# Spilling every streamed weight block to HBM once as bf16, and loading it from there in the later passes

**Profiler page.** How to read it: one execution, slowest core, us unless ns; L and a number is a source line. 1 busy time by engine, 2 the same in 40 slices (tenths; PEclk the granted TensorE clock), 3 DMA queues, 4 the chain that set the end, 5 groups by cost and what they waited for, 6 DMA issues and landing times.

```text
span 7902.6 us, 44010 instructions; the slowest of 8 cores (7863.7 to 7902.6 us)
## 1 busy us (share of the span) xinstructions
PE 4664.7 (59%) x13976; PEld 1484.5 (19%) x14256; DVE 2122.6 (27%) x2477; ACT 818.6 (10%) x1201; POOL 83.4 (1%) x132
## 2 busy tenths in 40 slices
PE   1365455564657657486677665566556665566655
PEld 1121111111111111111112222222222222222222
DVE  6431444334332332312221121211211111111112
ACT  1000011011201112022130100011000100001000
POOL 0000000000000000000000000000000000000000
PEclk9775655656565557655567888888888898888878
DMA  2012100301030002100014444444444444444444
GB/s 88 32 35 77 56 27 33 108 16 37 21 110 16 16 27 80 61 0 16 27 37 160 160 159 158 155 160 157 159 154 159 155 162 153 155 161 159 157 154 153
DMA packets 134850, 772.88 MB, mean 98 GB/s; under 512 B 17250, under 2 KB 25570, under 8 KB 49122
## 3 DMA queue, kind: packets, MB, share of 16 engines
q1 hardware_dynamic: 126434, 744.89, 28.3%
q0 software_dynamic: 8192, 25.17, 0.8%
HBM read 744.83 MB, written 25.17 MB: 97 GB/s over the span
## 4 chain that ended last, share of the span: by engine, by line
DMA 46%; PE 25%; DVE 22%; issue 4%; ACT 2%; DVEq 1%; ACTq 0%; another core or an unknown queue 0%; SPq 0%; POOL 0%; POOLq 0%
DMA xst<-w 17%; DMA wcbf<-w 16%; PE ps L437 5%; DMA wcbf<-wo 4%; DVE wcbb L673 4%; PE ps L531 4%; PE ps L586 4%; PE ps L579 4%; PE ps L542 3%; DVE ar L705 3%; DVE rowf L459 3%; DVE rowf L601 3%; DMA xtb<-xT 2%; PE ps L277 2%; DMA wcbf<-wv 2%
## 5 line engine op out<-in xcount | busy, mean ns | idle before, releaser
L714 PE MATMUL ps<-ar 128*128 128x512 bf16 x4012 | 1138.5, 444 | 827.3 <-DVEq L125 817.0
L682 PE MATMUL ps<-xnT,wcbb 128*128 128x512 bf16 x4016 | 1105.8, 434 | 605.9 <-DVEq L125 583.0
L714 PEld LDWEIGHTS ps<-ar 128*128 128x128 bf16 x4096 | 435.7, 110 | 1530.1 <-issue 1235.5
L673 DVE CAST wcbb<-wcbf 128x2048 bf16<-128x2048 f32 x256 | 314.1, 1227 | 1377.3 <-DMA wcbf<-w 1344.0
L682 PEld LDWEIGHTS ps<-xnT,wcbb 128*128 128x128 bf16 x4096 | 427.8, 108 | 1284.0 <-issue 998.1
L705 DVE CAST ar<-xst 128x2048 bf16<-128x2048 f32 x256 | 314.1, 1227 | 1289.9 <-DMA xst<-w 1289.9
L560 ACT ACTIVATE ar<-ps,cstS 128x512 bf16<-128x512 f32 x640 | 439.7, 687 | 1174.6 <-PE ps L542 645.0
L437 PE MATMUL ps<-xnT,wcbb 128*128 128x512 bf16 x1003 | 373.1, 549 | 224.7 <-DVEq L125 221.5
L690 ACT ACTIVATE ar<-ps,b0S 128x512 bf16<-128x512 f32 x256 | 175.9, 687 | 3001.4 <-PE ps L682 2961.2
L531 PE MATMUL ps<-ar 128*128 128x512 bf16 x613 | 350.2, 577 | 129.6 <-DVEq L125 114.2
L636 PE MATMUL ps<-ar,wcbb 128*128 128x512 bf16 x1003 | 311.5, 477 | 153.8 <-DVEq L125 147.6
(11 more groups left out here) (83 smaller groups left out, 1982.4 us busy)
## 6 DMA issues: line engine op xcount, KB each, us to landing
wcbf<-w SPq DMA_DIRECT2D x256, 1024.0 KB
xst<-w SPq DMA_DIRECT2D x256, 1024.0 KB
wcbf<-wq SPq DMA_DIRECT2D x64, 1024.0 KB
wcbf<-wo SPq DMA_DIRECT2D x64, 1024.0 KB
xst<-x SPq DMA_DIRECT2D x16, 1024.0 KB
wcbf<-wv SPq DMA_DIRECT2D x64, 256.0 KB
xtb<-xT SPq DMA_DIRECT2D x64, 256.0 KB
outT<-fst POOLq DMA_DIRECT2D x64, 256.0 KB, 4.2
```

The lines of the kernel that those rows point to most:

```text
L673: e.tensor_copy(wcbb[:, slot * 2048:(slot + 1) * 2048], wcbf[:, :])
L682: return e.matmul(bank[:, :], wcbb[:, slot * 2048 + ec * 128: slot * 2048 + (ec + 1) * 128], xnT[:, ec * S + sc * 512: ec * S + sc * 512 + ...
L714: return e.matmul(bank[:, :], ar[:, W1S_O + wslot * 2048 + i * 128: W1S_O + wslot * 2048 + (i + 1) * 128], ar[:, HACT_O + ncb * 512:HACT_O ...
```

**Timings so far.**

| | before |
|---|---|
| time, median of 2 runs | 7899.7 us (7896.18 to 7903.23) |
| the profiled execution: time / span of its slowest core | 7904.14 / 7902.6 us |
| PE busy / DVE busy / ACT busy, share of the span | 59% / 27% / 10% |
| HBM read / written | 744.83 / 25.17 MB |
| chain that ended last: DMA / PE / DVE | 46% / 25% / 22% |
| the largest lines of that chain | DMA `xst<-w` 17%, DMA `wcbf<-w` 16%, PE L437 5% |
| 3000 us of FFN (4900 to 7900): granted PE clock, rate of DMA | 0.85 of full speed, 157 GB/s |
| 1200 us of attention (2700 to 3900): the same | 0.59, 37 GB/s |

**Reference program.**

```python
xn = _layernorm(x)                       # x: [8, 2048, 2048] f32
q, k, v = xn @ Wq.T, xn @ Wk.T, xn @ Wv.T    # 16 query heads, 4 key/value heads, D = 128
q, k = rope(rms_norm(q, q_norm_w), rms_norm(k, k_norm_w))
Rq, Rk = xn @ Wrq.T, xn @ Wrk.T          # 12 heads of rank 32: a low-rank bias
bias = einsum('bhsr,bhtr->bhst', Rq, Rk) # first 4 heads made symmetric, times graph_scale
scores = einsum('bhsd,bhtd->bhst', q, k) / sqrt(128) + bias
out = softmax(causal(scores)) @ v
attn = out.reshape(B, S, E) @ Wo.T
ffn = gelu(xn @ W0.T + bias0) @ W1.T + bias1     # 2048 -> 8192 -> 2048
return x + attn + ffn
```

**Change tried.** A new HBM tensor `wbf` holds 160 weight blocks in bf16 (512 KB each). In the first attention pass the Wq and Wo blocks are loaded in f32 and cast as before, and the bf16 block is also stored to `wbf`; passes 2 to 4 load it from there straight into the bf16 slot, with no cast. All 128 blocks of W0 and W1 are converted during attention: after each head, 1, 2, 3 or 3 blocks (by pass) are loaded through a new queue that ScalarE issues, cast on VectorE and stored by GpSimd's queue. The FFN loads only bf16, into the two slots of `wcbb`, W1 too. The f32 buffer has two slots now, shared by everything that loads f32, `x` among it (`xst` is gone).

```diff
     def dma(q, dst, src, *waits):
-        sem = sLD if q == "sync" else sST
+        sem = {"sync": sLD, "gpsimd": sST, "scalar": sL2}[q]
...
-    wcbf = EC(nc.sbuf_tensor("wcbf", [128, 2048], F32))
+    wcbf = EC(nc.sbuf_tensor("wcbf", [128, 2, 2048], F32))
-    xst = EC(nc.sbuf_tensor("xst", [128, 2048], F32))
...
+    def feed32(src_ap, width=2048, q="sync", *extra):
+        sl = wstate["wfi"] % 2
+        wstate["wfi"] += 1
+        v = dma(q, wcbf[:, sl, 0:width], src_ap, wslot_free[sl], *extra)
+        return sl, v
...
+    def emit_spills(k):
+        for _ in range(k):
+            if spill_i[0] >= len(spill_q):
+                return
+            blk, srcfn = spill_q[spill_i[0]]
+            spill_i[0] += 1
+            fsl, v_w = feed32(srcfn(), 2048, "scalar")
+            bsl = sb_slot[0] % 2
+            sb_slot[0] += 1
+            def f_cast(e, bsl=bsl, fsl=fsl):
+                e.tensor_copy(wcbb[:, bsl * 2048:(bsl + 1) * 2048], wcbf[:, fsl, :])
+            op("vector", f_cast, (sL2, v_w), *wcbb_free_m[bsl])
+            v_cast = flush("vector")
+            wslot_free[fsl] = (sDV, v_cast)
+            WSP[blk] = dma("gpsimd", d_wbf[blk, :, :, :],
+                           wcbb[:, bsl * 2048:(bsl + 1) * 2048], (sDV, v_cast))
+            wcbb_free_m[bsl] = ((sST, WSP[blk]),)
...
-                v_w = dma("sync", wcbf[:, :], d_wq[h, :, :, :], wcbf_free_m)
+                if sc == 0:
+                    fsl, v_w = feed32(d_wq[h, :, :, :])
...
+                    WSP[128 + h] = dma("gpsimd", d_wbf[128 + h, :, :, :],
+                                       wcbb[:, slot * 2048:(slot + 1) * 2048],
+                                       (sDV, v_cast))
+                    mm_w = (sDV, v_cast)
+                else:
+                    v_w = dma("sync", wcbb[:, slot * 2048:(slot + 1) * 2048],
+                              d_wbf[128 + h, :, :, :], *wcbb_free_m[slot],
+                              (sST, WSP[128 + h]))
+                    mm_w = (sLD, v_w)
...
                 av_free[h % 2] = (sDV, flush("vector"))
                 rqs_free = (sPE, sPE.n)
+                emit_spills([1, 2, 3, 3][sc] if S == 2048 else 8)
...
         for j in range(64):
-            v_w = dma("sync", wcbf[:, :], d_w0[j, :, :, :], wcbf_free_b)
             slot = j % 2
-            def f_cast(e, slot=slot):
-                e.tensor_copy(wcbb[:, slot * 2048:(slot + 1) * 2048], wcbf[:, :])
...
+            v_w = dma("sync", wcbb[:, slot * 2048:(slot + 1) * 2048],
+                      d_wbf[j, :, :, :], *wcbb_free_b[slot], (sST, WSP[j]),
+                      (sPE, a_end_pe))
...
-                v_w = dma("sync", xst[:, :], d_w1[eoc, :, q * 16:(q + 1) * 16, :],
-                          xst_free)
-                wslot = (eoc * 4 + q) % 4
...
+                blk = 64 + eoc * 4 + q
+                slot = (eoc * 4 + q) % 2
+                v_w = dma("sync", wcbb[:, slot * 2048:(slot + 1) * 2048],
+                          d_wbf[blk, :, :, :], *wcbb_free_b[slot],
+                          (sST, WSP[blk]))
```

More of the change, by code:

```diff
@@ L63, in build @@
     d_y1sp = nc.dram_tensor("y1sp", [E, S], BF16, kind="Internal").ap()
+    d_wbf = nc.dram_tensor("wbf", [160, 128, NEC, 128], BF16, kind="Internal").ap()
     d_out = nc.dram_tensor("outT", [E, S], F32, kind="ExternalOutput").ap()
@@ L95, in build @@
     sST = Sem("sST")
+    sL2 = Sem("sL2")
     sPE = Sem("sPE")
@@ L98, in build @@
     sDV = Sem("sDV")
-    sems = [sLD, sST, sPE, sAC, sDV]
+    sems = [sLD, sST, sL2, sPE, sAC, sDV]
     def op(eng, fn, *waits):
@@ L154, in build @@
     ps = [EC(nc.psum_tensor("ps%d" % i, [128, 512], F32)) for i in range(8)]
+    wstate = {"wfi": 0}
+    wslot_free = [(sDV, 0), (sDV, 0)]
+    WSP = {}
+    def feed32(src_ap, width=2048, q="sync", *extra):
[3 more added lines that the diff above has]
+        return sl, v
     v0 = dma("sync", cstS[:, :], d_cst[:, :])
@@ L174, in build, with f_red, f_sq @@
     for st in range(NT):
[L175 to L178, removed]
+        xsl, v_x = feed32(d_x[st * 128:(st + 1) * 128, :])
+        def f_red(e, xsl=xsl):
+            e.reduce_sum(lnS[:, 0:1], wcbf[:, xsl, :], axis=AX.X)
         op("vector", f_red, (sLD, v_x))
         v_red = flush("vector")
-        def f_sq(e, st=st):
-            e.activation(ar[:, SQ_O:SQ_O + 2048], xst[:, :], AF.Square,
+        def f_sq(e, xsl=xsl):
+            e.activation(ar[:, SQ_O:SQ_O + 2048], wcbf[:, xsl, :], AF.Square,
                          accum_out=lnS[:, 1:2])
@@ L214, in build, with f_norm @@
         xslot = XN_O + (st % 2) * 2048
-        def f_norm(e, xslot=xslot):
-            e.tensor_scalar(ar[:, xslot:xslot + 2048], xst[:, :],
+        def f_norm(e, xslot=xslot, xsl=xsl):
+            e.tensor_scalar(ar[:, xslot:xslot + 2048], wcbf[:, xsl, :],
                             lnS[:, 7:8], lnS[:, 4:5], ALU.mult, ALU.add)
-        op("vector", f_norm, (sPE, xn_done_pe))
+        op("vector", f_norm, (sPE, xn_done_pe), (sAC, v_sq))
         last_norm_dv = flush("vector")
+        wslot_free[xsl] = (sDV, last_norm_dv)
         evac_dv = {}
@@ L241, in build, with f_foldkc @@
     v_xnT_dv = sDV.n
-    v_c = dma("sync", wcbf[:, 0:S], d_cos[:, :])
-    def f_foldkc(e):
-        e.tensor_scalar(ar[:, TK_O:TK_O + S], wcbf[:, 0:S],
+    csl, v_c = feed32(d_cos[:, :], S)
+    def f_foldkc(e, csl=csl):
+        e.tensor_scalar(ar[:, TK_O:TK_O + S], wcbf[:, csl, 0:S],
                         knwS[:, 0:1], None, ALU.mult)
@@ L248, in build, with f_foldks @@
     v_fkc = flush("vector")
-    v_s = dma("sync", wcbf[:, 0:S], d_sin[:, :], (sDV, v_fkc))
-    def f_foldks(e):
-        e.tensor_scalar(ar[:, TK_O + S:TK_O + 2 * S], wcbf[:, 0:S],
+    wslot_free[csl] = (sDV, v_fkc)
+    ssl, v_s = feed32(d_sin[:, :], S)
+    def f_foldks(e, ssl=ssl):
+        e.tensor_scalar(ar[:, TK_O + S:TK_O + 2 * S], wcbf[:, ssl, 0:S],
                         knwS[:, 1:2], None, ALU.mult)
@@ L254, in build @@
     v_fks = flush("vector")
-    wcbf_free = (sDV, v_fks)
+    wslot_free[ssl] = (sDV, v_fks)
     ps2_free = (sDV, 0)
-    wcbb_free = [(sPE, 0), (sPE, 0)]
+    wcbb_free = [((sPE, 0),), ((sPE, 0),)]
     psum_free = [(sDV, 0), (sDV, 0)]
@@ L264, in build, with f_cast @@
         src = {"k": d_wk, "rq": d_wrq, "rk": d_wrk}[kind]
-        v_w = dma("sync", wcbf[:, :], src[idx, :, :, :], wcbf_free)
+        fsl, v_w = feed32(src[idx, :, :, :])
         slot = it % 2
-        def f_cast(e, slot=slot):
-            e.tensor_copy(wcbb[:, slot * 2048:(slot + 1) * 2048], wcbf[:, :])
-        op("vector", f_cast, (sLD, v_w), wcbb_free[slot])
+        def f_cast(e, slot=slot, fsl=fsl):
+            e.tensor_copy(wcbb[:, slot * 2048:(slot + 1) * 2048], wcbf[:, fsl, :])
+        op("vector", f_cast, (sLD, v_w), *wcbb_free[slot])
         v_cast = flush("vector")
-        wcbf_free = (sDV, v_cast)
+        wslot_free[fsl] = (sDV, v_cast)
         for tc in range(NSC):
@@ L355, in build @@
                 psum_free[par] = (sDV, flush("vector"))
-        wcbb_free[slot] = (sPE, sPE.n)
+        wcbb_free[slot] = ((sPE, sPE.n),)
         it += 1
-    wv_free = wcbf_free
     vps_free = [(sAC, 0), (sAC, 0), (sDV, v_xnT_dv), (sDV, v_xnT_dv)]
@@ L362, in build, with f_cast @@
         for ec in range(NEC):
-            v_w = dma("sync", wcbf[:, 0:512], d_wv[ec * 128:(ec + 1) * 128, :], wv_free)
+            fsl, v_w = feed32(d_wv[ec * 128:(ec + 1) * 128, :], 512)
             slot = ec % 2
-            def f_cast(e, slot=slot):
-                e.tensor_copy(wcbb[:, slot * 2048:slot * 2048 + 512], wcbf[:, 0:512])
-            op("vector", f_cast, (sLD, v_w), wcbb_free[slot])
+            def f_cast(e, slot=slot, fsl=fsl):
+                e.tensor_copy(wcbb[:, slot * 2048:slot * 2048 + 512],
+                              wcbf[:, fsl, 0:512])
+            op("vector", f_cast, (sLD, v_w), *wcbb_free[slot])
             v_cast = flush("vector")
-            wv_free = (sDV, v_cast)
+            wslot_free[fsl] = (sDV, v_cast)
             for j in range(4):
@@ L392, in build @@
     y1_spills = []
-    wcbf_free_m = wv_free
     wcbb_free_m = wcbb_free
@@ L404, in build @@
     pend_end = None
+    spill_q = []
+    for j in range(64):
+        spill_q.append((j, lambda j=j: d_w0[j, :, :, :]))
+    for eoc in range(16):
+        for qq in range(4):
+            spill_q.append((64 + eoc * 4 + qq,
+                            lambda eoc=eoc, qq=qq: d_w1[eoc, :, qq * 16:(qq + 1) * 16, :]))
+    spill_i = [0]
+    sb_slot = [0]
+    def emit_spills(k):
[11 more added lines that the diff above has]
+            v_cast = flush("vector")
+            wslot_free[fsl] = (sDV, v_cast)
+            WSP[blk] = dma("gpsimd", d_wbf[blk, :, :, :],
+                           wcbb[:, bsl * 2048:(bsl + 1) * 2048], (sDV, v_cast))
+            wcbb_free_m[bsl] = ((sST, WSP[blk]),)
     aT_read_pe = 0
@@ L425, in build, with f_cast @@
                 h = half * 8 + hh
```

(68 more changed lines are left out.)

**Effect.** Run time went down by 15.1%.

| | before | after |
|---|---|---|
| time, median | 7888.9 us (10 runs) | 6746.8 us (11 runs) |
| ratio | | 0.8486, 95% interval 0.8449 to 0.8522 |
| the profiled execution: time / span of its slowest core | 7904.14 / 7902.6 us | 6671.56 / 6669.8 us |
| PE / DVE busy in the span | 4664.7 / 2122.6 us | 4336.9 / 1533.0 us |
| HBM read / written | 744.83 / 25.17 MB | 560.28 / 109.05 MB |

The ratio leaves out the executions in which cores of one die or both showed a lower granted clock; six of the eleven are of that kind, so the median of all lies above 0.8486 times before, which is about 6695 us.

A forecast was written before the change was run, and what follows sets the result against it. It took TensorE's waits for serial load and cast to bound the FFN before, and matmuls with loads beside them, plus small loads, after. 7900 - 1230 (FFN) - 320 (attention) + 440 (spills, stores) = 6790 us; predicted 6760, between 6450 and 7050 us.

The forecast's parts named there:

- 512 weight blocks at 4.1 us: FFN: halved load of about 3.8 us runs beside matmuls of 4.4 us; 4.0 to 4.2 us a block expected.
- 64 pairs of small loads: FFN: loads of xT and y1sp, 5.4 us, still stand in the weights' queue 64 times, 64 x 5.4 us.
- A load of half the size: FFN: 512 KB should take about 3.8 us, from 2.73 us for 256 KB and 5.87 us for 1 MB.
- fewer pauses: FFN: fewer pauses of TensorE should raise the granted clock a little, giving 4.0 to 4.2 us a block.
- the way to fail: FFN at TensorE's low clock, 3650 us, no gain; with spills fully exposed about 8450 us; slower by over 2%: 2%.
- the three terms: Attention gains: Wq about 48 x 2.5 us, Wo 48 x 3 us, x loads ahead 16 x 5 us; together some 320 us.
- the output projection: Attention passes 2 to 4: Wo loses its cast and part of its load from the path, about 48 x 3 us.
- the Q projection: Attention passes 2 to 4: Wq loses its cast and part of its load from the path, about 48 x 2.5 us.
- Loading x ahead: Attention: loads of x that run ahead give 16 x 5 us.
- The slower stores of the first pass: Attention, pass 1: slower stores cost about 40 us.
- The price of the spills: Attention, 128 blocks: VectorE waits for loads; 1.5 us for a head's first, 6 us each further one; some 400 us.
- that reduction: Attention spills: a lower charge for heads without a bias, within the some 400 us; no size of its own given.

**Why the prediction was right.**

The kernel was forecast at 6760 us, between 6450 and 7050 us, and measured at 6746.8 us, 0.8486 of before.

**The FFN carries the gain.** Forecast for its two weights, W0 and W1: 512 weight blocks at 4.1 us and 64 pairs of small loads (tiles of x and of the attention's result, `xT` and `y1sp`) at 5.4 us, 2445 us. Measured: 2438 us by the two matmul groups, 3678 us before, while all stages ahead of the FFN came out even within 3 us. The main cause is that a weight block now reaches its matmuls by one load of half the bytes, with no cast between that load and the next. Both halves of that were run alone. With f32 blocks kept but loaded ahead of the cast through two buffers, the FFN took 2986 us. With bf16 blocks that still take turns with a pass of VectorE as long as the old cast, it took 2824 us. So the order alone is worth 692 us, the bytes alone 854 us, and together 1240 us: with both, TensorE is idle for only 81.5 us in W0, so W0 has no more to gain.

That the sum came within 7 us is partly luck. W0 took 1003 us, 3.9 us a block, where 1050 us were forecast, and W1 with its small loads 1435 us, where 1395 us were. The terms of the whole forecast add up to 6790 us; the 6760 us that it states come without a reason, but the difference is small beside its range.

**A load of half the size is not half as long.** The prediction put it at 3.8 us, between 2.73 us for 256 KB and 5.87 us for 1 MB. In the FFN the median load of 512 KB took 3.4 us after the change, and that of 1 MB 4.9 us in the run with f32 blocks loaded ahead; the shortest ones of the chains shown here took 3.2 and 4.7 us. The step was somewhat too high, and so was the 1 MB load that it leaned on, one of the longer ones. A line through these pairs leaves, as an estimate, 1.7 to 1.9 us that no halving removes. The Trainium skill, "DMA: Bandwidth & Descriptors", section "Anatomy of one DMA — SWDGE (gpsimd) path", says that a DMA has a fixed part of about 2.0 us whatever its size (a figure for GpSimd's path); these loads come from SP's queue and agree in kind.

**The clock.** The prediction expected that fewer pauses would raise the granted clock a little, and named a low clock throughout as the way to fail. The mean granted clock of the FFN went from 0.85 to 0.91 and the matmuls of a block from 4.4 to 3.8 us. With the small loads taken off the weights' queue it was 1.00, and a block took 3.6 us. The way to fail did not come near. But the sum of the pauses does not tell the clock. Of the kernel after, the first W0 and the first W1 (columns: stretch, its length, then busy us and instructions of PE, weight loads, DVE, ACT and POOL, granted PE clock, DMA share, GB/s):

```profile
4223.00:4473.00 250.00, 230.40 (x1026) 96.65 (x1027) 0.00 (x0) 45.28 (x65) 0.00 (x0) 0.99 0.42 135
4473.00:4832.00 359.00, 258.31 (x1024) 103.86 (x1022) 23.08 (x32) 0.00 (x0) 8.64 (x16) 0.86 0.39 123
```

and the first W0 of the run with f32 blocks loaded ahead:

```profile
3875.00:4198.00 323.00, 232.65 (x1024) 95.74 (x1022) 78.52 (x64) 45.27 (x65) 0.00 (x0) 0.99 0.59 209
```

In that last W0 TensorE was idle for as large a share (90 of 323 us) as in W1 after the change (101 of 359 us), and yet the clock was 0.99 and not 0.86. The idle time there came in pauses of about 1.4 us, one before nearly every block; in W1 most of it came about 5 us at a time, around the small loads (medians over all four passes). With the small loads moved, the pauses of W1 itself were about 1.2 us and its clock 1.00. So in these traces the clock went with the length of the single pause.

**The small loads.** The prediction charged 345 us for the loads of xT and y1sp in the weights' queue. Issued from ScalarE's queue they left W1 373 us shorter, and the kernel ran at 0.7973 of before instead of 0.8486. The size was near, but not for the stated reason alone: TensorE's idle time in W1 fell by 250 us, and the other 123 us are matmul time that the higher clock gave back, which the charge did not hold. Each DMA here waits for the one before it on its own queue, so a small load holds up the weights for its whole time to landing. The Trainium skill, "DMA: Bandwidth & Descriptors", section "Issuing engines are not separate DMA queues", says that a second issuing engine saves only the sequencer's time, since the same DMA engines do the work; in this kernel the measurement goes another way, because what the second queue takes away is that wait.

**The gains in attention: some 320 us forecast (the three terms add up to 344 us), 343 us measured, but not made up as said.** In the last three passes the output projection gave 147 us (144 forecast) and the Q projection 146 us (120 forecast). Loading x ahead gave 8 us where 80 us were forecast. That step failed: the load of x, 5 us, was on the path before, but beside it ran the transposes and their evictions (102.3 to 106.4 us, while the load ran from 101.5 to 106.6 us), and these took its place. The chain of waits before, from one tile's normalisation over the next load to the next normalisation (start us, us, what):

```profile
100.06 1.35 DVE ar L216
...
101.52 5.03 DMA xst<-x
...
111.38 1.35 DVE ar L216
```

and after, where the evictions of the transposes (L246) fill that gap:

```profile
99.43 1.34 DVE ar L226
...
101.64 0.29 DVE xnT L246
...
110.66 1.35 DVE ar L226
```

A tile takes 11.3 us before and 11.2 us after. The V projection gave 42 us that the prediction had left out: its 64 loads, still in f32, no longer wait for the cast of the one before, 0.65 us each. The slower stores of the first pass, forecast at about 40 us, made the output projection there 19 us longer and the Q projection no longer than before.

**The price of the spills: about 400 us forecast, 330 us measured, by another mechanism.** The prediction said that the loads, one after another, would hold VectorE at about 6 us for each block after a head's first, and charged 1.5 us for the first. In the trace the waits in front of the 128 casts were 119 us for stores and 59 us for loads, beside 157 us of the casts. The second block of a head cost about as little as the first: 45 us for 32 blocks in the second pass, two to a head, 1.4 us each. The third cost about 7 us, since only two bf16 slots exist and the store of the first block needs up to 7 us to land: the heads of the third pass took 642 us with three blocks each and 536 us with two, 6.6 us for each third block. With two blocks after every head instead of 1, 2, 3 and 3, the same 128 blocks cost 212 us and the kernel ran at 0.8266 of before.

So the step that priced every further block by its load failed, and the sum was near by luck. The 128 blocks run out at the eleventh head of the last pass; there were 59 first, 43 second and 26 third blocks. By the prediction's prices these come to about 500 us, of which it took off some 100 us for heads without a bias, without a working. It charged the second blocks about 200 us too much, and that reduction and the third blocks, which cost more than 6 us, hid a part of it.

**What is left of the spill itself.** With f32 loads that run ahead, and only Wq and Wo spilled, the kernel already ran at 0.8756 of before. Spilling those two weights then takes 548 us more from the FFN (2986 to 2438 us) and gives 330 us back in attention: the ratio moves only from 0.8756 to 0.8486.

**Open.** Why some stores took 7 us, while the median time to landing over all 160 was 3.5 us, was not tried by itself. The trace points at the loads: the 82 stores with no load in flight beside them landed after 2.9 to 4.1 us, and all 52 that took over 4.2 us had loads beside them for at least 2.2 us. A store of 7.01 us, for which a third block's cast waited, had that block's own load beside it for 5.7 us. No run changes only that. Nor is it known why the FFN was 46 us shorter with two blocks after every head.

**What to carry to other kernels.**

When a chain reads load, cast, load, cast, try the second buffer first: here it cost no SBUF, since two slots of one buffer took the place of two single buffers, and it gave more than half of the FFN's gain (692 of 1240 us) without a byte of extra traffic. A copy of the weights in the smaller type pays on top of it if it is read often enough (four times here), but give its casts few enough blocks at a time that none waits for a store (slots of their own for the stores should do the same, which was not tried). And in a queue where each DMA waits for the last, count every small load at its full time to landing, and the clock that a long pause of TensorE may cost on top.

**What was not expected of the hardware.**

The time of 512 KB stores on GpSimd's queue spread from 2.9 to 8.2 us to landing (median 3.5 us), wide enough to make the third block of a head cost nearly five times the second (6.6 against 1.4 us). And pauses of TensorE of about 1.4 us before nearly every block left the granted clock at 0.99, while as large a share of idle time in pauses of about 5 us went with 0.86.
